# Two transformer layers in one pipeline of 64 jobs with eight equal slots per step, plain fp32 projections in layer two, and a third of the FFN's splitting on GpSimd

## The chip, the cores and the metric

The kernel runs on one core of a Trainium2 chip. The metric is device time in microseconds (us) from the start to the end of one execution, lower is better. Its engines are TensorE (PE in the profile, with PEld for its weight loads), VectorE (DVE), ScalarE (ACT), GpSimd (POOL) and SyncE (SP), which here only issues DMAs. The letter q behind an engine (SPq) stands for its sequencer, where DMAs are issued.

## What is computed

32 sequences of 256 tokens with 256 channels go through two layers, all in fp32. Layer one: adaptive RMS norm, attention with 16 heads of 16 channels and rotary positions, an output projection, a second adaptive norm, and a gated FFN of width 1024. Layer two: adaptive LayerNorm, attention with 16 heads, an output projection, a second adaptive LayerNorm, and no FFN.

```python
# layer one, cut
nx = _ada_rmsnorm(x, time_emb, w_norm1, ...)
q, k, v = nx @ wq + bq, nx @ wk + bk, nx @ wv + bv      # q, k get rotary positions
probs = softmax(einsum('bshd,bthd->bhst', q, k) / 4)
x = x + einsum('bhst,bthd->bshd', probs, v) @ wo + bo
nx = _ada_rmsnorm(x, time_emb, w_norm2, ...)
x = x + (gelu(nx @ w_gate) * (nx @ w_up)) @ w_down
# layer two, cut
h = _sln(hidden, w, ...)
q, k, v = split(h @ Wqkv.T + bqkv)
out = (softmax(q k) / 16) v @ Wp.T + bp
h1 = out + hidden
return _sln(h1, w, ...) + h1
```

## The kernel before

The orders of all engines are written out by hand, with semaphores between them. A layer is a software pipeline over the 32 sequences. Step i of it works on several of them at once: q, k and v of sequence i+1, the scores of i, the transposed scores, the exponentials and the product with v of i-1, the output projection and the second norm of i-2, and in layer one the FFN of i-2 and i-3. The two layers are two such pipelines, one after the other, with a stretch by hand between them in which the last FFN work of layer one is woven into the first steps of layer two. Layer two's input is read back from DRAM (`mid`).

**Products.** A fp32 operand is split into a high part, rounded to fp32r, and a low part, the rest. `exact` (lines 349 to 356) makes one product from three fp32r matmuls: high times high, low times high, high times low. The weights are split once, the activations in every step: the high part is a copy, the low part a subtraction (`norm_low`, `attn_low`, `qk_lower`, `hid_lower`). The FFN's `hid_lower` (line 872) runs on VectorE.

**Scores.** For each of eight slots of two heads, `scores` (line 393) writes `s_pair`, of which there is one; `maxima` (line 753) on VectorE takes the row maxima, and frees it. `scores_t` (line 407) computes the scores again, transposed, with the maxima as one more row, `exps` on ScalarE takes the exponentials, `pv` (line 420) multiplies by v. The operands lie in `stack`, in which each head has its high and low parts on 48 partitions, so that one matmul makes the split product. `build_stack` (line 1421) fills half of a stack, for four slots, by six DMAs of 128 KB on SyncE's queue, from `qk_hl`; slot 0 waits for the first half (`stack0`), slot 4 for the second (`stack1`). There are three stacks (`RING = 3`). `max_rows` (line 1432) writes the row of maxima by two small DMAs. In layer one, `swap` (line 1415) moves q and k by four DMAs for the rotary sum, which GpSimd and VectorE share (`rope_sum`, `times_cos`).

**The order in a step.** In layer one the eight slots come first (`first_part`), with some of the dense work in them, and then `second_part`: most of the FFN's products without any slot between them. In layer two everything lies in the eight slots. SyncE's queue is one list per step and works in order: an entry that waits holds those behind it. For layer two (lines 1461 to 1476) it is: x, the row of the second norm, the store, first half of the next stack, rows of maxima, the residual input (`load_res`), second half of the next stack, rows of maxima.

Of the kernel before, what the change touches and what calls it, by code (L numbers as in the profile page):

```python
# [13 lines left out]
P = 128  # L14
B = 32
# [52 lines left out]
class Events:  # L68


    def __init__(self, sem, layer):
        self.x_loaded = sem(f"x_loaded{layer}")
        self.res_loaded = sem(f"res_loaded{layer}")
        self.stored = sem(f"stored{layer}")
        self.stack0 = sem(f"stack0{layer}")
        self.stack1 = sem(f"stack1{layer}")
        self.rows0 = sem(f"rows0{layer}")
        self.rows1 = sem(f"rows1{layer}")
        self.s_made = sem(f"s_made{layer}")
        self.maxed = sem(f"maxed{layer}")  # L80
        self.t_made = sem(f"t_made{layer}")
        self.exped = sem(f"exped{layer}")
        self.pv_made = sem(f"pv_made{layer}")
        self.o_taken = sem(f"o_taken{layer}")
        self.o_turned = sem(f"o_turned{layer}")
        self.o_normed = sem(f"o_normed{layer}")
        self.a_turned = sem(f"a_turned{layer}")
        self.a_high = sem(f"a_high{layer}")
        self.a_low = sem(f"a_low{layer}")
        self.out_made = sem(f"out_made{layer}")  # L90
        self.res_rowed = sem(f"res_rowed{layer}")
        self.res_added = sem(f"res_added{layer}")
        self.msA = sem(f"msA{layer}")
        self.rstdA = sem(f"rstdA{layer}")
        self.scaledA = sem(f"scaledA{layer}")
        self.turnedA = sem(f"turnedA{layer}")
        self.affineA = sem(f"affineA{layer}")
        self.highA = sem(f"highA{layer}")
        self.lowA = sem(f"lowA{layer}")
        self.msB = sem(f"msB{layer}")  # L100
        self.rstdB = sem(f"rstdB{layer}")
        self.scaledB = sem(f"scaledB{layer}")
        self.qk_made = sem(f"qk_made{layer}")
        self.qk_biased = sem(f"qk_biased{layer}")
        self.qk_high = sem(f"qk_high{layer}")
        self.qk_low = sem(f"qk_low{layer}")
        self.v_made = sem(f"v_made{layer}")
        self.v_taken = sem(f"v_taken{layer}")
        self.m_turned = sem(f"m_turned{layer}")
        self.m_taken = sem(f"m_taken{layer}")  # L110
        self.link = sem(f"link{layer}")
        if layer == 0:
            self.swapped = (sem(f"swapped0{layer}"), sem(f"swapped1{layer}"))
            self.turnedB = sem(f"turnedB{layer}")
            self.affineB = sem(f"affineB{layer}")
# [22 lines left out]
def build_program(nc, x, w_all, w_small, vecs, condT, rows, tables, out):  # L138
    mid = nc.dram_tensor("mid", (B, S, D), F32, kind="Internal").ap()
    gs_rows = nc.dram_tensor("gs_rows", (B, 2 * D), F32, kind="Internal").ap()  # L140
    with ExitStack() as ctx:
# [14 lines left out]
        with nc.sbuf_tensor("stage0", [P, WCOLS], F32) as stage0:  # L156
            pass
# [1434 lines left out]
```

## Time and profile before

| | us |
|---|---|
| median of 3 runs | 2031.01 (2026.89 to 2040.22) |
| the profiled execution | 2032.76 |
| its span in the trace | 2030.9 |
| TensorE busy (matmuls) | 1832.9, 90% of the span |
| VectorE busy | 1472.1, 72% |
| ScalarE busy | 1193.3, 59% |
| GpSimd busy | 516.9, 25% |
| granted TensorE clock, mean | 0.965 of full speed |

The span runs from the first to the last instruction. An engine's busy time is the union of its instructions. Matmuls are pipelined and the profile lets each one last until its result is written, so rows of matmuls overlap, and the distance from one start to the next tells their cost better than their duration. A granted clock of 1.00 is 2.4 GHz, 0.50 is 1.2 GHz.

### The profile page before, as it was taken

What the parts mean: (1) busy time and instruction counts of PE and PEld (TensorE: products, weight loads), DVE (VectorE), ACT (ScalarE), POOL (GpSimd) and SP (SyncE); (2) the same over time, 40 slices, a digit from 0 to 9 for tenths busy, and PEclk for the clock granted to TensorE, in tenths of its full rate; (3) what the DMA queues carried; (4) which work ended last, traced back from release to release, by engine and by line L of the source; (5) the groups of instructions that cost most, each with busy time, mean ns of one, the idle gap of its engine ahead of it and who ended that gap; (6) DMA issues with size and microseconds to landing.
All of it is one profiled execution on the core that took longest, in us unless ns stands there. A gap on an engine that the chain in (4) does not pass through costs nothing.

```text
span 2030.9 us, 48922 instructions
## 1 busy us (share of the span) xinstructions
PE 1832.9 (90%) x17232; PEld 1493.7 (74%) x17232; DVE 1472.1 (72%) x2701; ACT 1193.3 (59%) x1963; POOL 516.9 (25%) x457
## 2 busy tenths in 40 slices
PE   5689999899999999999999999978999999999995
PEld 4478788788878877887887887876666666666663
DVE  5666767667676767667676766457898888989884
ACT  3345555555555555555555555536767777777773
POOL 4212221221222122112212211101232323333333
PEclk8689999999999999999999999999999999999998
DMA  6554453354344434444543543146878788887872
GB/s 184 84 74 74 78 81 67 67 85 74 69 77 79 71 69 79 80 69 73 85 71 67 81 72 58 43 63 105 139 127 136 126 137 127 136 133 127 135 123 61
DMA packets 168420, 187.25 MB, mean 92 GB/s; under 512 B 20994, under 2 KB 138290, under 8 KB 167636
## 3 DMA queue, kind: packets, MB, share of 16 engines
q1 hardware_dynamic: 168276, 185.06, 53.6%
q8 instruction: 123, 2.02, 0.5%
q14 instruction: 21, 0.17, 0.0%
HBM read 49.60 MB, written 16.84 MB: 33 GB/s over the span
## 4 chain that ended last, share of the span: by engine, by line
PE 61%; issue 15%; DVE 12%; DMA 5%; SPq 3%; POOL 2%; ACT 1%; DVEq 0%; POOLq 0%; ACTq 0%
PE d_bank L353 15%; PE d_bank L354 12%; PE d_bank L355 12%; PE s_pair L403 7%; PE o_bank L427 7%; DVE mx L759 5%; PE d_bank L359 4%; PE t_pair L416 3%; DMA gated<-qk 3%; SPq L1418 2%; DVE qk_hl L855 2%; DMA stack<-qk_hl 1%; POOL rstdb L1317 1%; SPq L1428 1%; ACT qk L1105 1%
## 5 line engine op out<-in xcount | busy, mean ns | idle before, releaser
L759 DVE TENSOR_REDUCE mx<-s_pair 128x4 f32<-128x1024 f32 x512 | 626.7, 1224 | 202.7 <-PE s_pair L403 197.0
L1073 ACT ACTIVATE probs<-t_pair 128x1024 f32<-128x1024 f32 x512 | 524.3, 1024 | 413.3 <-PE t_pair L416 409.1
L403 PE MATMUL s_pair<-stack 48*128 48x256 f32 x2048 | 264.7, 338 | 141.4 <-DVE mx L759 100.2
L403 PEld LDWEIGHTS s_pair<-stack 48*128 48x128 f32 x2048 | 157.4, 190 | 226.6 <-DVE mx L759 120.8
L427 PE MATMUL o_bank<-probs,val 128*17 128x256 f32 x4096 | 277.0, 389 | 17.7 <-ACT oT L1081 17.7
L353 PE MATMUL d_bank<-nbh,wh 128*128 128x256 f32 x992 | 291.5, 294 | 0.7 <-ACT nf L1088 0.7
L354 PE MATMUL d_bank<-nbh,wl 128*128 128x256 f32 x992 | 279.5, 282 | 0.0
L355 PE MATMUL d_bank<-nbl,wh 128*128 128x256 f32 x992 | 279.1, 281 | 0.0
L1317 POOL TENSOR_TENSOR rstdb<-msb,mhalf 128x2 f32<-128x2 f32 x64 | 44.5, 695 | 681.7 <-DVE msb L783 517.4
L416 PE MATMUL t_pair<-stack 49*128 49x256 f32 x2048 | 209.2, 283 | 4.8 <-ACT probs L1073 4.6
L353 PEld LDWEIGHTS d_bank<-nbh,wh 128*128 128x128 f32 x992 | 187.3, 189 | 15.8 <-issue 8.9
L354 PEld LDWEIGHTS d_bank<-nbh,wl 128*128 128x128 f32 x992 | 187.6, 189 | 0.0
L355 PEld LDWEIGHTS d_bank<-nbl,wh 128*128 128x128 f32 x992 | 187.2, 189 | 0.0
L427 PEld LDWEIGHTS o_bank<-probs,val 128*17 128x17 f32 x4096 | 95.6, 98 | 110.0 <-ACT oT L1081 18.6
L869 DVE TENSOR_TENSOR gated<-gated,d_bank 128x512 f32<-128x512 f32 x124 | 85.3, 688 | 120.2 <-PE d_bank L355 99.5
L1317 POOL TENSOR_TENSOR rstda<-msa,mhalf 128x2 f32<-128x2 f32 x64 | 44.8, 699 | 491.0 <-DVE msa L786 274.8
L416 PEld LDWEIGHTS t_pair<-stack 49*128 49x128 f32 x2048 | 161.8, 191 | 8.4 <-ACT probs L1073 5.6
L1140 ACT ACTIVATE hid_h<-gated 128x512 fp32r<-128x512 f32 x128 | 80.4, 628 | 147.0 <-DVE gated L869 147.0
L353 PE MATMUL d_bank<-nah,wh 128*128 128x256 f32 x512 | 159.3, 311 | 0.0
L353 PE MATMUL d_bank<-wh,hid_h 128*128 128x256 f32 x496 | 151.4, 305 | 0.8 <-DVE hid_l L874 0.8
L874 DVE TENSOR_TENSOR hid_l<-gated,hid_h 128x512 fp32r<-128x512 f32 x128 | 88.4, 690 | 82.6 <-ACT hid_h L1140 82.5
L354 PE MATMUL d_bank<-nah,wl 128*128 128x256 f32 x512 | 148.1, 289 | 0.0
(143 smaller groups left out, 4121.8 us busy)
## 6 DMA issues: line engine op xcount, KB each, us to landing
stack<-qk_hl SPq DMA_DIRECT2D x768, 128.0 KB, 4.7
x_in<-in_x SPq DMA_DIRECT2D x32, 256.0 KB, 4.3
qk_sw<-qk SPq DMA_DIRECT2D x128, 64.0 KB, 2.0
gated<-qk SPq DMA_DIRECT2D x128, 64.0 KB, 2.0
x_res<-in_x SPq DMA_DIRECT2D x32, 256.0 KB, 3.0
mid<-x_ffn SPq DMA_DIRECT2D x32, 256.0 KB, 2.3
x_in<-mid SPq DMA_DIRECT2D x32, 256.0 KB, 3.7
x_res<-mid SPq DMA_DIRECT2D x32, 256.0 KB, 3.6
```

The costliest lines, as they stand in the source:

```text
L353: mm(o, ah, bh, start=start and k == 0, stop=False, skip_group_check=True)
L354: mm(o, al, bh, start=False, stop=False, skip_group_check=True)
L355: last = mm(o, ah, bl, start=False, stop=stop and k == n - 1, skip_group_check=True)
L359: return mm(o, a, ident[:, :], start=True, stop=True, is_transpose=True)
L403: last = mm(s_bank[par][:, q * S:(q + 1) * S], stack[p0:p0 + ROWS, r, sl, 0, q * P:(q + 1) * P], stack[p0:p0 + ROWS, r, sl, 1, :], start=T ...
L416: last = mm(t_bank[par][:, k * S:(k + 1) * S], stack[p0:p0 + ROWS + 1, r, sl, 1, k * P:(k + 1) * P], stack[p0:p0 + ROWS + 1, r, sl, 0, :], ...
L427: last = mm(o_bank[32 * j:32 * j + HD + 1, 0:S], val[:, r, k, 4 * g + j, :], probs[:, g % 2, k, j, :], start=k == 0, stop=k == TT - 1, ski ...
L759: V.tensor_reduce(mx[:, half, :, s::HALF].rearrange("p q c -> p c q"), s_pair[:, :, :].rearrange("p c (q k) -> p c q k", q=TT), AX_X, ALU. ...
L869: V.tensor_tensor(gated[:, p % 2, :, :], gated[:, p % 2, :, :], o[:, :].rearrange("p (t n) -> p t n", t=2), ALU.mult).then_inc(n.multed, 1)
L874: V.tensor_tensor(hid_l[:, 2 * p:2 * p + 2, :], gated[:, p % 2, :, :], hid_h[:, 2 * p:2 * p + 2, :].bitcast(F32), ALU.subtract).then_inc(n ...
L1073: A(probs[:, g % 2, :, j:j + 2, :].rearrange("p k j q -> p j k q"), t_pair[:, :, :].rearrange("p c (k q) -> p c k q", k=TT), ACT.Exp, scal ...
L1317: G.tensor_tensor(rstd[which][:, :], ms[which][:, :], mhalf[:, :], ALU.pow).then_inc(done, 1)
```

## The change

- **One pipeline.** The 64 jobs (32 sequences, two layers) go through one pipeline with one set of semaphores. The stretch by hand between the layers is gone: the last FFNs of layer one and the first projections of layer two meet in the same steps.
- **Equal slots.** The work of a step of layer one that stood behind the slots is spread over all eight slots. Banks of PSUM are assigned by a table (`USES`, `ORDER`) instead of by a rotation. A step now also holds the last `pv` of job i-2 and the upper half of the maxima of job i-1, in its slot 0. In layer one the gelus stand in two places, slots 1 and 7.
- **Two stacks instead of three** (`STACKS = 2`), four buffers for v, and the second half of a stack is built at the start of the step that uses it, no longer in the step before.
- **Layer two in plain fp32.** Its q, k, v and output projections are plain fp32 matmuls (`full`) with unsplit weights (`w1`) and activations. The splits of their inputs go; q and k are split straight from PSUM, in quarters (`qk1_higher`, `qk1_lower`). The output projection and the sum with the residual input are made in two halves, in different slots: the second half of the sum (`add1_res`) is in slot 0 of the next step.
- **GpSimd** makes the low half of the FFN's activations (`hid_lower`), four subtractions of 128x512 per step of layer one, between its other work.

```diff
-RING = 3
-FIRST_LOOPED, LAST_LOOPED = 3, 30
-LAST_ITERATION = B + 2
+STACKS = 2
+VALS = 4
+LOOPED = ((4, 28), (36, 60))
+LAST_ITERATION = JOBS + 2
...
+            def full(o, pairs):
+
+                last = None
+                for k, (a, b) in enumerate(pairs):
+                    last = mm(o, a, b, start=k == 0, stop=k == len(pairs) - 1, skip_group_check=True)
+                return last
...
+            def project1_qk(i, L, t, q):
+
+                j, name = i + 1, f"{'QK'[q]}{t}"
+                o = bank_of(1, name)
+                if t == 0 and q == 0:
+                    wait(pe, n.affineA, j, 2, 2)
+                wait_bank(pe, i, L, name, 1)
+                c = (2 * t + q) * P
+                full(o[:, 0:S], [(w(w1, k, c, c + P), nfA[:, k, :]) for k in range(KT)]).then_inc(n.qk_made, 1)
...
+                    if sl == 0:
+                        if on(i - 2, L):
+                            pv(i - 2, (m - 2) % VALS, 3)
+                        if on(i - 1, L):
+                            max_turn(i, L, i - 1, 1)
+                        if on(i - 3, L, 0):
+                            ffn_in(i, L, i - 3, "U0", wh[2], wl[2], n.up_made)
+                            ffn_in(i, L, i - 3, "U1", wh[2], wl[2], n.up_made)
+                        if on(i + 1, L, 1):
+                            project1_v(i, L, 0)
...
+                    if sl == 4:
+                        if on(i, L):
+                            max_turn(i, L, i, 0)
+                        if on(i + 1, L, 0):
+                            project_qk(i, L, 1)
+                        if on(i - 3, L, 0):
+                            ffn_out(i, L, 0, 0)
+                        if on(i + 1, L, 1):
+                            project1_qk(i, L, 1, 0)
+                    if sl == 5:
+                        if on(i + 1, L, 1):
+                            project1_qk(i, L, 1, 1)
+                        if on(i - 3, L, 0):
+                            ffn_out(i, L, 0, 1)
+                            ffn_out(i, L, 1, 0)
...
+                        if on(i - 3, L, 1):
+                            add1_res(i - 3, 1)
+                            sums(i - 3, 1, 1)
...
+            def load_res(j, L):
+                wait(sp, n.res_added, j - 1, 2, 2)
+                sp.dma_start(x_res[:, :, :], source(j, L)).then_inc(n.res_loaded, 16)
...
+            def step(i, m, L, woven=None):
+                if on(i + 2, L):
+                    load_x(i + 2, L)
+                if on(i - 3, L, 1):
+                    load_gs(i - 3)
+                if on(i, L):
+                    stack_free(i)
+                if on(i - 2, L):
+                    load_res(i - 2, L)
+                if on(i, L):
+                    build_stack(i, m % STACKS, 1)
+                if on(i - 1, L):
+                    max_rows(i - 1, (m - 1) % STACKS, 1)
+                if on(i + 1, L, 0):
+                    swap(i + 1, 0)
+                if on(i, L):
+                    max_rows(i, m % STACKS, 0)
+                if on(i + 1, L, 0):
+                    swap(i + 1, 1)
+                if on(i + 1, L):
+                    build_stack(i + 1, (m + 1) % STACKS, 0)
+                if on(i - 3, L):
+                    store(i - 3, L)
```

How the orders move, at the three places of which the prediction speaks. In the rows `x2` is a repetition, and a name in brackets a semaphore that is waited for.

SyncE's queue in the loop of layer two, before, around the residual input. The first six-DMA half of a stack stands ahead of these rows.

```order
L1435 DMA stack<-mxT 2x4x128 [waits m_taken1]
L260 REGISTER_ALU
L1408 ISA [waits res_added1]
L1408 DMA x_res<-mid 128x2x256
L1428 DMA stack<-qk_hl 16x4x512 [waits t_made1,qk_low1]
L1428 DMA stack<-qk_hl 16x8x256 x2
L1428 DMA stack<-qk_hl 16x4x512
L1428 DMA stack<-qk_hl 16x8x256 x2
L262 REGISTER_ALU
L1435 DMA stack<-mxT 2x4x128 [waits m_taken1]
```

The same now:

```order
L213 ISA [waits t_made]
L1289 ISA [waits res_added]
L1289 DMA x_res<-mid 128x2x256
L213 ISA
L1315 DMA stack<-qk_hl 16x4x512 [waits qk_low]
L1315 DMA stack<-qk_hl 16x8x256 x2
L1315 DMA stack<-qk_hl 16x4x512
L1315 DMA stack<-qk_hl 16x8x256 x2
L213 ISA
L1322 DMA stack<-mxT 2x4x128 [waits m_taken]
```

Before, these six DMAs filled the stack of the next step; now they fill the upper half of the stack of the step that is running, and stand behind a residual input that waits for `res_added` of the job three behind.

VectorE in the loop of layer two, before, the stretch with the residual sum (`x_mid`):

```order
L759 TENSOR_REDUCE mx<-s_pair 128x2x2 [waits s_made1,m_turned1]
L759 TENSOR_REDUCE mx<-s_pair 128x2x2 [waits s_made1]
L843 TENSOR_TENSOR x_mid<-d_bank,x_res 128x512 [waits shifted1,res_rowed1,out_made1]
L759 TENSOR_REDUCE mx<-s_pair 128x2x2 [waits s_made1,res_added1]
L771 BN_STATS st6b<-x_mid 128x6 [waits rstdB1]
```

And now, from the start of a step:

```order
L213 ISA [waits m_turned]
L675 TENSOR_REDUCE mx<-s_pair 128x2x2 [waits s_made]
L213 ISA
L777 TENSOR_TENSOR x_mid<-d_bank,x_res 128x256 [waits out_made]
L690 BN_STATS st6b<-x_mid 128x6 [waits res_added]
```

The sum that frees `x_res` now ends behind the first maxima of a step.

GpSimd in the loop of layer one, before (the rotary sum of q0 and k0, then of q1 and k1, then the root of the first norm):

```order
L1327 TENSOR_TENSOR qk_sw<-qk_sw,rope 128x512 [waits swapped00]
L262 ISA
L1330 TENSOR_TENSOR qk<-qk,qk_sw 128x512 [waits coss0,sins0]
L1327 TENSOR_TENSOR gated<-gated,rope 128x512 [waits swapped10]
L262 REGISTER_ALU
L1330 TENSOR_TENSOR qk<-qk,gated 128x512 [waits coss0,sins0]
```

And now:

```order
L1195 TENSOR_TENSOR qk_sw<-qk_sw,rope 128x512 [waits swapped0]
L213 REGISTER_ALU
L1199 TENSOR_TENSOR qk<-qk,qk_sw 128x512 [waits coss,sins]
L213 REGISTER_ALU
L1203 TENSOR_TENSOR hid_l<-gated,hid_h 128x512 [waits h_high]
L213 ISA
L1184 TENSOR_TENSOR rstdb<-msb,mhalf 128x2 [waits scaledB,msB]
```

The fourth `hid_lower` stands behind the first rotary sum.

## Rows read from the trace of the kernel before

**Rows 1.** The page: the span, and the DMA issues of `swap` with us to landing

```profile
span 2030.9 us, 48922 instructions
...
qk_sw<-qk SPq DMA_DIRECT2D x128, 64.0 KB, 2.0
```

**Rows 2.** Busy time by stretch: start:end, length, engines, granted clock, DMA share, GB/s

```profile
0.00:150.24 150.24, 98.28 (x688) 80.96 (x689) 91.87 (x166) 57.10 (x94) 43.69 (x34) 0.80 0.58 116
150.24:1256.72 1106.48, 1040.95 (x9574) 896.48 (x9572) 755.89 (x1390) 627.07 (x1007) 249.40 (x223) 0.98 0.44 74
1256.72:1377.12 120.40, 104.43 (x892) 90.05 (x891) 66.36 (x130) 55.74 (x89) 9.79 (x11) 0.97 0.26 50
1377.12:1979.35 602.23, 559.16 (x5795) 406.60 (x5792) 532.61 (x967) 432.64 (x747) 194.64 (x173) 1.00 0.80 130
1979.35:2030.90 51.55, 30.06 (x294) 19.58 (x290) 25.37 (x50) 20.77 (x29) 19.38 (x17) 0.85 0.27 62
```

**Rows 3.** Groups by line in 150.24 to 1256.72, then 1377.12 to 1979.35: the maxima

```profile
L759 DVE TENSOR_REDUCE mx<-s_pair 128x4 f32<-128x1024 f32 x224 | 274.3, 1224 | 104.3 <-PE s_pair L403 102.7
...
L759 DVE TENSOR_REDUCE mx<-s_pair 128x4 f32<-128x1024 f32 x240 | 293.7, 1224 | 58.9 <-PE s_pair L403 55.4
```

**Rows 4.** Timeline of SyncE's queue, layer two: start, us, line, DMAs issued

```profile
1788.17 3.90 SPq L1428 DMA_DIRECT2D stack<-qk_hl  x6
1792.28 1.17 SPq L1435 DMA_DIRECT2D stack<-mxT  x2
1793.72 0.40 SPq L1408 DMA_DIRECT2D x_res<-mid  x1
```

**Rows 5.** DMA issues at 1791.45 (the sixth of those six), with us to landing

```profile
stack<-qk_hl SPq DMA_DIRECT2D x1, 128.0 KB, 5.3
```

**Rows 6.** Busy time by stretch: the stretch in which their packets move

```profile
1789.20:1796.80 7.60, 7.10 (x69) 5.32 (x69) 7.00 (x19) 5.78 (x12) 1.70 (x3) 1.00 0.97 139
```

**Rows 7.** Timeline of TensorE in layer two

```profile
1787.37 0.50 PE L403 MATMUL s_pair<-stack 48*128 48x256 f32 x4
1788.04 1.06 PE L427 MATMUL o_bank<-probs,val 128*17 128x256 f32 x16
1789.03 0.39 PE L353 MATMUL d_bank<-wh,ath 128*128 128x256 f32 x1
1789.84 0.27 PE L359 MATMUL d_bank<-ident,mx 128*16 128x128 f32 x1
1790.04 0.50 PE L403 MATMUL s_pair<-stack 48*128 48x256 f32 x4
```

**Rows 8.** Timeline of TensorE in the set-up: two plain fp32 products

```profile
30.66 1.03 PE L384 MATMUL o_bank<-stage,oT 128*128 128x256 f32 x4
```

**Rows 9.** Timeline of VectorE in layer two

```profile
1787.37 0.68 DVE L855 TENSOR_TENSOR qk_hl<-qk,qk_hl 128x512 fp32r<-128x512 f32 x1
...
1790.59 1.23 DVE L759 TENSOR_REDUCE mx<-s_pair 128x4 f32<-128x1024 f32 x1 [0.17 <-PE s_pair L403]
...
1796.71 1.57 DVE L855 TENSOR_TENSOR qk_hl<-qk,qk_hl 128x512 fp32r<-128x512 f32 x1
```

**Rows 10.** Timeline of ScalarE in layer two

```profile
1790.82 1.02 ACT L1073 ACTIVATE probs<-t_pair 128x1024 f32<-128x1024 f32 x1 [0.91 <-PE t_pair L416]
...
1792.00 0.25 ACT L1120 ACTIVATE mxT<-d_bank 16x128 fp32r<-16x128 f32 x1
```

**Rows 11.** SyncE's queue in layer one; groups by line and form of GpSimd and ScalarE

```profile
752.54 2.50 SPq L1418 DMA_DIRECT2D qk_sw<-qk  x4
...
L1330 POOL TENSOR_TENSOR qk<-qk,qk_sw 128x512 f32<-128x512 f32 x32 | 40.9, 1278 | 60.5 <-DVE qk L850 60.5
...
L1073 ACT ACT_TABLE_LOAD x31 | 39.8, 1283 | 11.8 <-PE t_pair L416 11.4
```

**Rows 12.** A wait of TensorE at 620 to 627, and the stretch behind it

```profile
PE s_pair L403 <- issue: 2.2, 1, 2.2
...
620.00:629.70 9.70, 7.50 (x53) 7.16 (x52) 6.02 (x9) 4.65 (x6) 0.00 (x0) 0.82 0.03 5
```

More of the change, by code:

```diff
@@ L324, in rope_slots @@
-        def rope_slots(i, stage):
-            if isinstance(i, int) and 0 <= i < 2:
-                return ((9, 11), (12, 14), (13, 15))[stage]
-            return ((6, 8), (9, 12), (10, 13))[stage]
-        def peeled(step, first, last):
-            for i in range(first, last):
-                step(i, i % RING)
-        def looped(eng, step):
-            with eng.Fori(FIRST_LOOPED, LAST_LOOPED - RING + 1, RING) as r:
-                for j in range(RING):
-                    step(r + j, (FIRST_LOOPED + j) % RING)
+                eng.wait_ge(s, j * per + c)
@@ new lines, in wait_bank, with run @@
+        def wait_bank(eng, i, L, name, layer):
+            here = place(name, layer)
+            k = next(u[1] for u in USES[layer] if u[0] == name)
+            for back in range(3):
+                if isinstance(i, int) and i - back < -2:
+                    return
+                for where, bank, j, s, per, c in reversed(uses_of(i - back, L)):
+                    if bank == k and (back or where < here):
+                        wait(eng, s, j, per, c)
+                        return
+        def run(eng, step, first, last):
+            for i in range(first, last):
+                step(i, i % VALS, None)
@@ L342, in build_program, with looped @@
+        def looped(eng, step, layer):
+            first, last = LOOPED[layer]
+            with eng.Fori(first, last - VALS + 1, VALS) as r:
+                for k in range(VALS):
+                    step(r + k, (first + k) % VALS, layer)
         block = ctx.enter_context(nc.Block())
@@ new lines, in bias_row, with scores @@
+                mm(o, ones[0:1, 0:P], bo_row[0:1, layer, :], start=False, stop=True).then_inc(row_made, 1)
+            def scores(j, r, sl):
+                if sl == 0:
+                    wait(pe, n.stack0, j, 96, 96)
+                if sl == HALF:
+                    wait(pe, n.stack1, j, 96, 96)
+                wait(pe, n.maxed, j, SLOTS, sl)
+                for q in range(TT):
+                    for par in range(2):
+                        p0 = 64 * par
+                        last = mm(s_bank[par][:, q * S:(q + 1) * S], stack[p0:p0 + ROWS, r, sl, 0, q * P:(q + 1) * P],
+                                  stack[p0:p0 + ROWS, r, sl, 1, :], start=True, stop=True)
+                last.then_inc(n.s_made, 1)
@@ new lines, in scores_t @@
+            def scores_t(j, r, sl):
+                if sl == 0:
+                    wait(pe, n.rows0, j, 32, 32)
+                if sl == HALF:
+                    wait(pe, n.rows1, j, 32, 32)
+                wait(pe, n.exped, j, SLOTS, sl)
+                for k in range(TT):
+                    for par in range(2):
+                        p0 = 64 * par
+                        last = mm(t_bank[par][:, k * S:(k + 1) * S], stack[p0:p0 + ROWS + 1, r, sl, 1, k * P:(k + 1) * P],
+                                  stack[p0:p0 + ROWS + 1, r, sl, 0, :], start=True, stop=True)
+                last.then_inc(n.t_made, 1)
@@ L617, in _ @@
             net_in(0)
[L618 removed]
+            step(-2, -2 % VALS, None)
             pe.wait_ge(second_in, 16)
             net_out(0)
[L621 to L627 removed]
@@ L974, in _ @@
+            step(-2, -2 % VALS, None)
             dve.wait_ge(first_in, 16 * 3)
```

1828 lines of the change are left out of this document (812 added, 1016 removed).

## The prediction, made before the changed kernel was run

> **What bounds the kernel now.** I read the span first [rows 1], then busy time by stretch [rows 2], cut where steps begin. Eight maxima make a step, so the 224 of layer one are 28 steps and the 240 of layer two 30 [rows 3]: 1106.48 / 28 = 39.5 us and 602.23 / 30 = 20.1 us per step. In layer one TensorE is busy 1040.95 / 28 = 37.2 us of a step, VectorE 27.0, and the DMA engines 44%; TensorE bounds it, with 2.3 us idle. In layer two TensorE is busy 18.6 us of 20.1, VectorE 17.8, and the DMA engines 80%: three resources are near their end. The rest is 150.2 us up to step 3 (set-up and three steps), 120.4 us for the passage between the layers, and 51.6 us for the last step and the tail.
>
> Then I read one stack's way through SyncE's queue, since the change takes the third stack away. Six DMAs take 3.90 us to issue [rows 4], 0.65 each, so the last is issued 3.3 us after the first; it lands 5.3 us later [rows 5]. Half a stack is there **8.6 us after its first issue**. It isn't the queue alone: in this stretch the 16 engines are 97% busy and move 139 GB/s [rows 6]. Before, this time was hidden, since a stack was started a step ahead.
>
> The Trainium skill (DMA: Bandwidth & Descriptors, Bandwidth and Anatomy of one DMA) has it otherwise: copies within SBUF go at the fabric's 435 GB/s behind a fixed cost of about 2.0 us. By it the sixth DMA would land some 2.3 us after its issue and the half stack after 5.6, an estimate from that page; the trace has 5.3 and 8.6, and the sum goes by the trace.
>
> **The change, part by part.**
>
> *Fp32 products in layer two.* The two products of the set-up are four matmuls, and span 1.03 us from the first start to the last end [rows 8]. With 0.39 for the last one's own duration, as the dense matmul at 1789.03 has it [rows 7], they start 0.21 to 0.22 us apart, and a product (two of them) costs 0.43. The split product is three matmuls: six of them take 0.81 [rows 7], 0.40 a product. Sixteen products per step give +0.5 us; with six at the plain distance of 0.12 and no cost of switching it would be +1.2. I take +1, so TensorE has 19.6 us of work. VectorE loses two subtractions of 0.68 [rows 9] and changes two for four short ones; ScalarE loses a copy. Neither bounds.
>
> *Two stacks, and the upper half built in its own step.* This is the main term. Let T0 be the start of slot 0's scores.
> - The maxima start 0.55 after the scores (1790.04 [rows 7], 1790.59 [rows 9]) and take 1.23. Behind them is the half sum, about 0.4 (more than half of the 0.68 of a 128x512 subtraction): 2.2. Only then may SyncE issue `x_res`; 0.1 for the semaphore, 0.67 from it to the next DMA (0.40, and the gap of 0.27 ahead of 1793.72 [rows 4]): 2.9.
> - Half a stack, 8.6, and 0.4 for `x_res` ahead of it on the engines: it lands at **T0 + 11.9**. TensorE comes to slot 4 after four pairs of scores (0.67 each, 1787.37 to 1788.04), two `pv` (0.99), one turn of maxima (0.20) [rows 7], four fp32 products and twelve turns at 0.11: 10.2. It waits 1.7.
> - From slot 4 (T): the turn of the lower maxima is issued at 0.67 + 0.99 = 1.7; ScalarE's exponentials start 0.78 after the scores (1790.04 [rows 7], 1790.82), and from there to the end of the copy of the maxima it is 1.43 [rows 10]: 2.2, and 0.2 for semaphores: 2.4. Two rows of maxima and the gap take 1.44 (1792.28 to 1793.72 [rows 4]): 3.8. Then the lower half of the next stack, 8.6: **T + 12.4**. TensorE is done with slots 4 to 7 after 9.2 and waits 3.2.
>
> Step: 11.9 + 12.4 = 24.3 us. Neither half hides the other, because each is released by scores that wait for the one ahead of it. After a pause of 2.2 us in layer one the granted clock was 0.82 over the 9.7 us around it [rows 12]. The pauses here are 1.7 and 3.2, and some matmuls of slot 0 or 4 will run at 1.2 GHz; +0.3, so **24.6**. Bounds: 23.3 (no clock, no queueing, quick semaphores) and 26.3 (pv, scores and turns ahead of both releases at half clock).
>
> *Layer one, equal slots and GpSimd.* TensorE's work stays 37.2, less some switching between small and large matmuls. What was idle behind the maxima in the first part goes, and two waits come. The rotary chain starts in slot 3: a pair of scores, 12 fp32r matmuls at 0.12 and 0.2 for switching, 2.3; the bias by ScalarE, about 0.9 and a semaphore each way; `swap`, of which the last of four is issued 1.9 behind the first [rows 11] and lands 2.0 later [rows 1]: 7.3. Then three operations of GpSimd at 1.28 [rows 11], sine, sum, and the fourth `hid_lower` behind them: 11.1. TensorE reaches the second half of the down product in slot 5 after slot 3 (0.67, 24 matmuls, 0.6 of switching and small waits: 4.2), slot 4 (0.67, 0.99, 0.20 and 24 matmuls: 4.8) and a pair of scores: 9.7. It waits **1.4**. In slot 1 the turn of o into its second bank waits for the gelu of the third quarter, which stands behind exponentials and a table load of 1.28 [rows 11]: 0.8. Together 2.2, about what goes: **39.5** again. Two more table loads per step (2.6 on ScalarE, 22 busy of 39.5) lie beside TensorE but for that 0.8. Bounds: 38.0 (waits of 0.8) and 41.5. For the upper one: the same subtraction took 0.68 and 1.57 [rows 9], the second while GpSimd worked; two such delays can lie in the chain to the stack.
>
> The Trainium skill (SBUF — State Buffer, SBUF: two separate sides) says a VectorE operation with two SBUF inputs and a GpSimd operation exclude each other for a whole instruction. By it two meetings in the chain would cost up to 1.28 each, an estimate of 2.6 us; the one meeting that rows 9 show cost 0.89.
>
> *The passage and the ends.* It goes: the last FFNs fall into steps 32 to 34. Start to step 3: 150.2, less most of an FFN (72 matmuls of 0.12 are 8.6 us) that moves into step 3 and on, plus the load of `w1` and a second bias row, about 5: 147 (140 to 160). Steps 3 to 33 are 31 at 39.5 = 1224.5; step 34, without the first two gate products, 36; steps 35 to 63 are 29 at 24.6 = 713.4; the tail behind the last scores, 51.6 less a step of 20.1: 31.
>
> Sum: 147 + 1224.5 + 36 + 713.4 + 31 = 2151.9, and 1.9 around the span, **2154**. The profiled execution was 2032.8, 1.8 above the median of the runs, so the change is +121 or 6%. Against before: layer two 29 x 4.5 = +132, the passage about -60 (120.4 less 39.5 and 20.1), and +49 for steps 32 to 34, jobs of layer two at the price of layer one, less the shorter ends.
>
> **Rivals.**
> - *The half stacks arrive in time.* Place: slots 0 and 4 of layer two. For: the page's rate above, and fewer DMAs meet in the queue. Against: 8.6 and 97% [rows 4 to 6]. The loop must fall from 24.3 under 20.4 (19.6 of work and 0.8 idle): half a stack in 6.6 us. Time: 2154 - 29 x 4.2 = 2032, no change. Chance 0.08.
> - *Faster, equal slots pay in full.* Besides that, the wait for `hid_lower` must stay under 0.4: it decides at a rotary chain of 10.1 instead of 11.1. Layer one 37.6, layer two 19.8: 2154 - 31 x 1.9 - 29 x 4.8 = 1956. For: 2.3 us idle per step now. Against: three 1.28s in a row. Chance 0.07.
> - *GpSimd holds VectorE up.* Three delays of 0.9 in the chain to `hid_lower` and the lower half stack instead of none make 42 of a step of layer one: 2154 + 31 x 2.5 = 2232. It decides once two operations of that chain meet GpSimd's. For: 1.57 against 0.68. Against: VectorE has 12 us of slack. Chance 0.07.
> - *The clock stays low in layer two.* Its 19.6 us would be 38: 2154 + 29 x 13.5 = 2546. For: rows 12. Against: 1.00 over its 602 us now, and pauses that are short beside the work between them. Chance 0.03.
>
> **Numbers.** Forecast 0.75, rivals 0.08, 0.07, 0.07 and 0.03. Time 2154. Its own bounds: layer two -38 to +49, layer one -46 to +62, start -7 to +13; two of these together at most, so 2080 to 2235. That range holds the forecast nearly whole and the third rival, 8 in 10. A measurement of this kernel can tell 1% from no change. Faster by over 1%: 0.07; within 1%: 0.08; slower: 0.85.
>
> **What would show it.** TensorE's waits for the DMA `stack<-qk_hl`, at slots 0 and 4 of each step of layer two, 3 and 1.7 us, some 140 in sum; steps of 24.6 between every eighth maxima; SyncE's queue waiting for `x_mid` ahead of `x_res`; a DMA share of 0.65 in layer two; a wait for `hid_l` of 1.4 in slot 5 of layer one. It is wrong if a step of layer two is under 22 (half a stack lands faster, or is released earlier) or one of layer one is outside 38 to 41.5.

## The result, and the profile after

The changed kernel takes **2218.9 us** (median of 4 runs, 2216.2 to 2221.9) against 2034.2 (2026.9 to 2040.2) for the kernel before on the same chip: a ratio of 1.091, 95% interval 1.0868 to 1.0952. It is slower by 9%. The forecast was 2154 in a range of 2080 to 2235: right in the sign, inside the range, and 65 us too low. The experiments ran in sets on other chips, where the kernel before had medians of 2033.6 to 2038.2; versions from different sets are best compared by their ratios to it.

The profiled execution took 2216.2 us. Its stretches are cut at the same places as those of [rows 2]: steps 0 to 2, 3 to 30, 31 to 34, 35 to 62, and the rest. In each row, after the bounds of the window, stand its length and the busy time of each engine, then the granted clock of TensorE, the DMA share and GB/s:

```profile
core 0: us, PE busy (x) PEld busy (x) DVE busy (x) ACT busy (x) POOL busy (x), PEclk, DMA share, GB/s
0.00:148.64 148.64, 90.25 (x581) 71.26 (x581) 81.36 (x155) 51.22 (x83) 40.86 (x33) 0.79 0.53 118
148.64:1311.08 1162.44, 1066.57 (x9580) 921.86 (x9576) 725.43 (x1288) 697.00 (x1065) 399.29 (x337) 0.95 0.39 72
1311.08:1492.43 181.35, 153.83 (x1292) 124.84 (x1288) 84.30 (x163) 95.64 (x145) 33.22 (x30) 0.97 0.30 53
1492.43:2161.74 669.31, 594.07 (x4984) 384.32 (x4980) 486.67 (x945) 395.45 (x642) 179.18 (x167) 0.94 0.61 110
2161.74:2214.40 52.66, 35.66 (x299) 21.08 (x295) 26.01 (x58) 21.86 (x31) 21.76 (x19) 0.80 0.28 67
```

Layer one is 1162.44 / 28 = **41.5 us** per step (39.5 before), layer two 669.31 / 28 = **23.9** (20.1 before). The granted clock is 0.95 and 0.94 where it was 0.98 and 1.00 [rows 2].

**Layer two.** One step on TensorE: slot 0, the `pv` behind it, slot 4, and the next slot 0. Then SyncE's queue in the same step:

```profile
start us, us, engine line op out<-in xcount [idle before <-releaser]
1753.32 0.80 PE L334 MATMUL s_pair<-stack 48*128 48x256 f32 x4 [2.13 <-DMA stack<-qk_hl]
...
1754.47 1.91 PE L358 MATMUL o_bank<-probs,val 128*17 128x256 f32 x16
...
1765.03 0.50 PE L334 MATMUL s_pair<-stack 48*128 48x256 f32 x4
...
1777.18 0.79 PE L334 MATMUL s_pair<-stack 48*128 48x256 f32 x4 [2.10 <-DMA stack<-qk_hl]
```

```profile
1755.94 0.37 SPq L1289 DMA_DIRECT2D x_res<-mid  x1
1756.42 3.81 SPq L1315 DMA_DIRECT2D stack<-qk_hl  x6
1760.37 8.04 SPq L1322 DMA_DIRECT2D stack<-mxT  x4
1768.53 3.88 SPq L1315 DMA_DIRECT2D stack<-qk_hl  x6
```

Slot 0 waits 2.1 us for the lower half of its stack. Slot 4 doesn't wait in this step: the upper half, issued at 1756.42, lands 7.7 later, at 1764.1, 0.9 ahead of it. (In the median of 26 steps it lands 11.1 behind slot 0 and slot 4 comes 11.8 behind it.) In the loop the waits of TensorE are these (in total, times, longest):

```profile
PE s_pair L334 <- DMA stack<-qk_hl: 57.8, 30, 2.2
PE d_bank L292 <- DVE qk_hl L795: 10.9, 26, 0.5
```

Of these 30 waits, 26 are at slot 0, some 2.1 us in each step, and 4 at slot 4, 3.8 us in sum. The granted clock in the step above (the last three figures are clock, DMA share and GB/s):

```profile
1753.30:1757.50 4.20, 4.18 (x29) 2.28 (x29) 1.99 (x3) 1.57 (x3) 0.00 (x0) 0.60 0.29 91
1757.50:1775.08 17.58, 17.17 (x150) 11.46 (x149) 15.53 (x31) 12.19 (x20) 6.42 (x6) 1.00 0.61 97
```

Behind the pause the first 4.2 us run mostly at the lower of the two clock levels, 1.2 GHz: the `pv` takes 1.91 instead of the 1.06 of [rows 7]. So from slot 0 to slot 4 it is 11.7 us, not the 10.2 that the prediction added up.

That is so in 24 of the 27 steps from 36 to 62, with pauses of 1.9 to 2.2. Behind three pauses (2.3, 2.1 and 1.9) the clock stayed at full, and there TensorE came to slot 4 before the upper half had landed, and waited 0.2, 1.2 and 1.8 us. (The fourth of those waits, 0.5 us, had a late landing.) One of the three:

```profile
1945.12 0.51 PE L334 MATMUL s_pair<-stack 48*128 48x256 f32 x4 [2.13 <-DMA stack<-qk_hl]
...
1956.66 0.50 PE L334 MATMUL s_pair<-stack 48*128 48x256 f32 x4 [1.24 <-DMA stack<-qk_hl]
...
1945.10:1949.30 4.20, 4.18 (x41) 2.83 (x42) 2.88 (x4) 2.51 (x5) 0.00 (x0) 1.00 0.34 100
```

So two things lie side by side between slot 0 and slot 4: the landing, 11.1, and the work at a lowered clock, 11.7.

**Layer one.** The wait that leads is

```profile
PE d_bank L283 <- POOL hid_l L1203: 72.5, 28, 3.2
```

and in the step at 896.65 it comes about so (SyncE's swap, VectorE's cosine, GpSimd's three operations, TensorE, and the windows behind):

```profile
914.37 3.46 SPq L1302 DMA_DIRECT2D qk_sw<-qk  x4
...
919.28 0.69 DVE L782 TENSOR_TENSOR qk<-qk,rope 128x512 f32<-128x512 f32 x1 [1.70 <-DMA qk_sw<-qk]
...
919.33 1.78 POOL L1195 TENSOR_TENSOR qk_sw<-qk_sw,rope 128x512 f32<-128x512 f32 x1 [7.07 <-DMA qk_sw<-qk]
921.19 1.26 POOL L1199 TENSOR_TENSOR qk<-qk,qk_sw 128x512 f32<-128x512 f32 x1
922.41 1.27 POOL L1203 TENSOR_TENSOR hid_l<-gated,hid_h 128x512 fp32r<-128x512 f32 x1
...
923.82 0.55 PE L283 MATMUL d_bank<-wh,hid_h 128*128 128x256 f32 x1 [3.13 <-POOL hid_l L1203]
...
923.82:928.00 4.18, 4.18 (x22) 4.18 (x23) 2.22 (x3) 0.00 (x0) 1.90 (x2) 0.59 0.00 0
928.00:938.21 10.21, 10.21 (x100) 8.87 (x98) 4.83 (x8) 6.68 (x11) 2.17 (x2) 1.00 0.83 156
```

The fourth `hid_l` had its input from ScalarE long before: GpSimd was idle for 7.07 us with it queued behind the rotary sine, which waited for the swap. And again a clock of 0.59 for 4.2 us behind the pause. The clock fell so behind 26 of the 28 such pauses; behind the other two, of 2.2 us each, it stayed at 1.00.

**The passage.** Steps 31 to 33 take 48.1, 47.9 and 47.9 us. The second of them, and what TensorE waited for in it (its first four rows):

```profile
1359.17:1407.07 47.90, 39.53 (x334) 32.25 (x330) 21.76 (x44) 24.71 (x38) 8.73 (x8) 0.96 0.29 50
...
PE d_bank L283 <- DVE qk_hl L795: 2.1, 1, 2.1
PE d_bank L283 <- DVE atl L756: 1.8, 1, 1.8
PE d_bank L296 <- DVE qk_hl L795: 1.3, 1, 1.3
PE d_bank L296 <- DVE x_mid L764: 0.9, 1, 0.9
```

TensorE is idle for 8.4 us of it, in small waits that VectorE and ScalarE end.

### The profile page after: what moved, and what is told of

The parts are those of the page before. It is cut to its first block, busy times and chain, and to the rows that moved or that the text cites. A ratio compares the mean times of both kernels' runs of the same rounds, so it can differ in the third digit from the quotient of the medians.

```text
span 2214.4 us, 47923 instructions
## 1 busy us (share of the span) xinstructions
PE 1940.4 (88%) x16720; PEld 1523.4 (69%) x16720; DVE 1403.8 (63%) x2605; ACT 1261.2 (57%) x1964; POOL 674.3 (30%) x585
## 4 chain that ended last, share of the span: by engine, by line
PE 39%; issue 24%; DMA 10%; POOL 7%; SPq 7%; ACT 6%; DVE 5%; POOLq 0%; ACTq 0%; DVEq 0%
DMA stack<-qk_hl 9%; PE d_bank L283 6%; PE o_bank L358 6%; PE d_bank L292 5%; SPq L1315 5%; PE s_pair L334 5%; PE d_bank L285 5%; PE d_bank L284 5%; POOL hid_l L1203 5%; PE d_bank L296 4%; PE t_pair L347 3%; SPq L1322 1%; DVE gated L810 1%; ACT probs L968 1%; ACT nfA L991 1%
## 5 line engine op out<-in xcount | busy, mean ns | idle before, releaser
L283 PE MATMUL d_bank<-nbh,wh 128*128 128x256 f32 x1024 | 306.0, 299 | 2.5 <-ACT nfA L991 2.2
L358 PE MATMUL o_bank<-probs,val 128*17 128x256 f32 x4096 | 291.9, 405 | 0.1
L285 PE MATMUL d_bank<-nbl,wh 128*128 128x256 f32 x1024 | 290.8, 284 | 0.0
L1203 POOL TENSOR_TENSOR hid_l<-gated,hid_h 128x512 fp32r<-128x512 f32 x128 | 163.8, 1280 | 338.0 <-ACT hid_h L1067 338.0
L283 PE MATMUL d_bank<-wh,hid_h 128*128 128x256 f32 x512 | 170.4, 333 | 81.0 <-POOL hid_l L1203 72.5
L283 PEld LDWEIGHTS d_bank<-nbh,wh 128*128 128x128 f32 x1024 | 196.7, 192 | 19.8 <-issue 14.8
L283 PEld LDWEIGHTS d_bank<-wh,hid_h 128*128 128x128 f32 x512 | 116.4, 227 | 100.8 <-issue 100.7
L1199 POOL TENSOR_TENSOR qk<-qk,qk_sw 128x512 f32<-128x512 f32 x64 | 81.8, 1278 | 314.1 <-DVE qk L782 312.2
L284 PE MATMUL d_bank<-wh,hid_l 128*128 128x256 f32 x512 | 162.7, 318 | 0.0
L285 PE MATMUL d_bank<-wl,hid_h 128*128 128x256 f32 x512 | 162.6, 318 | 0.0
L1195 POOL TENSOR_TENSOR qk_sw<-qk_sw,rope 128x512 f32<-128x512 f32 x64 | 94.2, 1472 | 214.6 <-DMA qk_sw<-qk 214.6
```

What stands on the lines that cost most here:

```text
L283: mm(o, ah, bh, start=start and k == 0, stop=False, skip_group_check=True)
L284: mm(o, al, bh, start=False, stop=False, skip_group_check=True)
L285: last = mm(o, ah, bl, start=False, stop=stop and k == len(pairs) - 1, skip_group_check=True)
L358: last = mm(o_bank[32 * h:32 * h + HD + 1, 0:S], val[:, v, k, 4 * g + h, :], probs[:, g % 2, k, h, :], start=k == 0, stop=k == TT - 1, ski ...
L1195: G.tensor_tensor(qk_sw[:, t, :, :], qk_sw[:, t, :, :], rope[:, 1:2, :].broadcast_to([P, 2, S]), ALU.mult).then_inc(n.sins, 1)
L1203: G.tensor_tensor(hid_l[:, 2 * p:2 * p + 2, :], gated[:, p, :, :], hid_h[:, 2 * p:2 * p + 2, :].bitcast(F32), ALU.subtract).then_inc(n.h_l ...
```

## The experiments

Each kernel was timed beside the kernel before; ratios are to that. Experiments 1 to 3, 5 and 6 start from the changed kernel (2 holds 1), 4 joins 2 and 3, and 7 to 11 build on 4.

**1. The upper half first.**

```
 step(i, m, L) of SyncE, layer two:
-  load_res(i - 2)
   build_stack(i, m % STACKS, 1)
   max_rows(i - 1, ..., 1)
+  load_res(i - 2)
```

> The changed kernel, but in layer two SyncE issues the upper half of a stack ahead of x_res, and x_res behind the upper maxima; nothing else. Theory (the forecast's main step: two half stacks in a chain, each released by a wait in SyncE's queue): the upper half no longer waits for x_mid, so it lands before slot 4. From slot 0 to slot 4 only TensorE's work is left, 10.2 us by the forecast's sum, and from slot 4 to the next slot 0 the trace of the changed kernel has 1777.18 - 1765.03 = 12.15: 22.3 instead of 23.9 per step, 29 x 1.6 = 46 less, 2173 us. Rival, the engines' rate alone bounds (DMA share 0.61, a half stack takes 8 us wherever it starts, and now meets the other one): 23.9 stays, 2219.

Measured: **2211.7 us**, ratio 1.0859 (1.0831 to 1.0886), 7 us less; 23.8 per step. SyncE now issues the upper half at 1750.96, 2.5 us ahead of slot 0 (1753.49), where it was 3.1 behind, and it lands 8.7 behind slot 0. The waits at slot 4 are gone, those at slot 0 stay:

```profile
1750.96 3.87 SPq L1317 DMA_DIRECT2D stack<-qk_hl  x6
...
PE s_pair L334 <- DMA stack<-qk_hl: 55.4, 26, 2.2
```

The premise fell, not the queue's rule. The clock now falls behind all 27 pauses, so slot 0 to slot 4 takes 11.7 in all of them: where the landing no longer holds TensorE, the lowered clock still does. Moving the upper half alone gives 2 us over the loop.

**2. Both halves first.**

```
 step(i, m, L) of SyncE, layer two, besides edit 1:
+  build_stack(i + 1, (m + 1) % STACKS, 0)
   max_rows(i, m % STACKS, 0)
-  build_stack(i + 1, (m + 1) % STACKS, 0)
```

> As the run before it, and in layer two the lower half of the next stack is issued ahead of this job's lower maxima too. Theory: it waits for the subtraction of K0 alone, about 2.0 us behind slot 4's scores instead of 3.5, and lands 10.6 behind them: 10.2 + 10.6 = 20.8 per step, another 29 x 1.5 = 44 less, 2130 us. Rival, the maxima's rows, now behind six DMAs, come late for the transposed scores of slot 0 and give it back: 22.3 stays, 2173.

Measured: **2159.2 us**, ratio 1.0597 (1.0562 to 1.0633); 21.9 per step. TensorE at slots 4 and 0, and SyncE's issue of the lower half between them:

```profile
1747.39 0.50 PE L334 MATMUL s_pair<-stack 48*128 48x256 f32 x4
...
1750.75 3.88 SPq L1317 DMA_DIRECT2D stack<-qk_hl  x6
...
1759.44 0.50 PE L334 MATMUL s_pair<-stack 48*128 48x256 f32 x4 [1.38 <-DMA stack<-qk_hl]
```

In this step the release came hardly earlier, 3.4 us behind slot 4 (3.5 in experiment 1), and slot 4 to slot 0 is still 12.05; on the mean the release is 2.9 behind, and slot 4 to slot 0 takes 11.55 instead of 12.2. More went on the other side of the loop: slot 0 to slot 4 takes 10.2 us (1737.16 to 1747.39) instead of 11.7. The pause at slot 0 is 0.8 to 1.4 instead of 2.1, and the granted clock over the loop is 0.99:

```profile
1518.58:2088.36 569.78, 520.46 (x4632) 341.09 (x4628) 467.79 (x885) 365.66 (x598) 167.66 (x156) 0.99 0.76 121
```

So a pause of 2.1 us costs 1.5 more behind it in most steps. Behind 25 of these 27 shorter pauses the clock stayed at 1.00; behind two, of 1.40 and 1.41, it fell to 0.59, and slot 0 to slot 4 took 11.8 there too. The release was late for another reason, on VectorE: K0's low half (L795) stood behind the moments, of which one operation met GpSimd, and the maxima of slot 4:

```profile
1748.04 1.16 DVE L706 TENSOR_SCALAR msa<-mva 128x2 f32<-128x2 f32 x1
1749.12 1.21 DVE L675 TENSOR_REDUCE mx<-s_pair 128x4 f32<-128x1024 f32 x1
1750.25 0.47 DVE L795 SCALAR_TENSOR_TENSOR qk_hl<-d_bank,vec,qk_hl 128x256 fp32r<-128x256 f32 x1
```

The first of these rows decides it. In 10 of 26 steps that operation took 0.17 us, and the release came 2.4 to 2.5 us behind slot 4; where it took 1.0 to 1.3, the release came 3.2 to 3.5 behind.

**3. The fourth `hid_l` ahead of the rotary sum.**

```
 step(i, m, L) of GpSimd:
+  hid_lower(i - 3, 3)
   rope_sum(i + 1, 0)
-  hid_lower(i - 3, 3)
```

> The changed kernel, but GpSimd makes the fourth hid_l ahead of the rotary sum of the first half instead of behind it; nothing else. Theory: TensorE's wait of 2.6 us for hid_l in slot 5 goes, and with it part of the half clock behind it (matmuls at 0.21 instead of 0.12 for 4.6 us): a step of layer one is 37.9 instead of 41.5, 28 x 3.6 = 101 less, 2118 us. Rival one, the clock stays as it is: only the 2.6 goes, 2219 - 28 x 2.6 = 2146. Rival two, the rotary sum now waits 1.3 longer and with it the lower half stack, and TensorE waits at slot 0 instead: 2219.

Measured: **2134.9 us**, ratio 1.0477 (1.0449 to 1.0505); layer one 38.6 per step, 2.9 less. The wait for `hid_l` isn't among TensorE's waits any more; the clock of layer one is 0.99, and two smaller waits came, of which this one leads:

```profile
147.64:1229.27 1081.63, 1036.93 (x9580) 885.26 (x9576) 692.62 (x1288) 697.16 (x1065) 405.63 (x336) 0.99 0.42 77
...
PE d_bank L296 <- DVE xn L713: 12.4, 12, 2.1
```

Neither 2.6 (the wait alone) nor 3.6: clock and wait both came back, and the new waits took a part (0.4 per step here, 0.2 for the stack).

**4. The three edits together.** 

> The three edits of the runs before it together: in layer two both half stacks issued ahead of what stood before them, in layer one the fourth hid_l ahead of the rotary sum. Theory: the two layers don't share a step, so the gains add: 2219 - 90 - 101 = 2028 us, level with the kernel before the change (2034). Rival, the passage between the layers and the tail take part of it back: above 2050.

Measured: **2077.1 us**, ratio 1.0200 (1.0174 to 1.0225): 142 less than the changed kernel, and 60 + 84 by the two runs alone. They add. The 2028 was too low by what edits 2 and 3 had missed, not by the passage: steps 31 to 34 take 182.8 (181.4 in the changed kernel).

**5. `hid_l` on VectorE again**, a part of the change undone (on the changed kernel):

```
-GpSimd:  hid_lower(i - 3, 0), ... (i - 3, 3)
+VectorE: hid_lower(i - 3, p) behind gate_up(i - 3, p)   (the last in slot 4, behind add_res)
```

> The changed kernel, but the four subtractions that make hid_l are on VectorE again (0.68 each), each behind a product of the gate; nothing else: this part of the change undone. Theory (what cost time was the fourth one's place in GpSimd's queue, not GpSimd's slower arithmetic): as with hid_l ahead of the rotary sum, 84 us less, 2135. Rival one, GpSimd's operations hold VectorE up besides: below 2125. Rival two, VectorE's 2.7 us more per step meet TensorE's waits for it: above 2150.

Measured: **2138.0 us**, ratio 1.0525 (1.0476 to 1.0574); layer one 38.7 per step.

```profile
148.72:1232.99 1084.27, 1034.17 (x9580) 882.99 (x9576) 771.10 (x1400) 696.57 (x1065) 263.10 (x226) 0.99 0.41 77
```

Against experiment 3 GpSimd has 5 us less per step and VectorE 2.8 more, and the time is nearly the same. What cost some 80 us was the place of one operation in a queue, not the engine that makes it.

**6. Half of each product of layer two left out**, so this kernel computes something else (on the changed kernel):

```
-  for k, (a, b) in enumerate(pairs):
+  for k, (a, b) in enumerate(pairs[:1]):      # in full()
```

> The changed kernel, but every plain fp32 product of layer two runs over the first half of its contraction only (that part of the computation is left out): 8 matmuls per step instead of 16, 3.5 us of TensorE's work, 1.7 of them in slots 0 to 3. Theory: the loop is work from slot 0 to slot 4 (11.7 us in the changed kernel) and the chain of the lower half from there (12.15). The work falls to 9.9, but the upper half lands 10.8 behind slot 0 (1764.1 - 1753.3) and takes over: 10.8 + 12.15 = 23.0 per step instead of 23.9, 28 x 0.9 = 26 less, 2193 us. Rival one, TensorE's whole work bounds: 20.4 per step, 2120. Rival two, it isn't in the loop at all: 2219.

Measured: **2211.5 us**, ratio 1.0884 (1.0836 to 1.0932), 1.0910 for the changed kernel; still 23.9 per step, and steps 31 to 34 are 6 us shorter. Over the loop (waits, then a window), and at one slot 4:

```profile
PE s_pair L334 <- DMA stack<-qk_hl: 86.3, 39, 3.3
...
1511.59:2133.80 622.21, 500.29 (x4213) 299.50 (x4213) 453.43 (x884) 358.76 (x598) 166.69 (x156) 0.86 0.63 111
...
1763.32 0.50 PE L334 MATMUL s_pair<-stack 48*128 48x256 f32 x4 [1.03 <-DMA stack<-qk_hl]
```

Here is slot 4's wait, 11.3 us behind slot 0 (1752.06), as the prediction had it: with less work ahead of it TensorE meets the upper half's landing, in 14 of 26 steps. In 11 of the other 12 slot 0 to slot 4 takes 11.6 to 12.9 all the same, with no wait at slot 4 but at a clock of 0.63 to 0.71. Slot 0's wait grows to between 2.5 and 3.3, as less work stands in that half too, and the clock of the loop falls from 0.94 to 0.86. So TensorE's work fell by 3.5 us per step at full clock, and longer pauses and a lower clock took all of it back. The run shows that there is nothing to gain from less work beside these stacks. What the plain fp32 products cost against the split ones it doesn't show.

**7. K0's low half early.** On the three edits:

```
 step(i, m, L) of VectorE, layer two:
   slot 3:  sums(i + 2, 0, 0), sums(i + 2, 0, 1)
+           qk1_lower(i + 1, 0, 1)
-           moments(i + 2)
   slot 4:  maxima(i, 4)
+           moments(i + 2)
-           qk1_lower(i + 1, 0, 1)
```

> The run with all three edits (2077 us), and in layer two VectorE makes the low half of K0 in slot 3, right behind ScalarE's high half, instead of in slot 4 behind the moments of the next input and a maxima; the moments go behind that maxima. Theory: the lower half stack is what slot 0 waits for (32.1 us in 26 steps, 1.2 each, in the run with both halves first), and its release is VectorE's subtraction, which started 3.4 us behind the end of K0's product. Made 2.5 us earlier the wait goes: 21.9 - 1.2 = 20.7 per step, 2077 - 28 x 1.2 = 2043 us. Rival, the copies' engines (DMA share 0.76) set the pace: 21.9 stays, 2077.

Measured: **2041.7 us**, ratio 1.0062 (1.0024 to 1.0100); 20.5 per step. The lower half is issued 0.7 us behind slot 4 (1655.73, slot 4 at 1655.04) and the stack wait is gone from the loop. That 2043 came out is in part luck. By the ratios the edit gave 28 us and not 34, and the kernel before was 4.6 us faster in this set of runs. In the profiled executions the steps of the loop gained 36, and steps 31 to 33 lost 6.5 (151.8 in sum). The likely cause of the loss, not traced: VectorE now waits for K0 in slot 3 with an FFN's work queued behind.

**8. K1's low half early as well.**

```
 slot 5:  qk1_lower(i + 1, 1, 0)
+         qk1_lower(i + 1, 1, 1)
          [moments, scale_x]
-         qk1_lower(i + 1, 1, 1)
```

> As the run before it, and VectorE makes the low half of K1 directly behind that of Q1, ahead of the scaling of the input (in the steps between the layers ahead of the moments and the scaling of the middle row). Theory: TensorE's wait for this subtraction in slot 5 (14.9 us in 25 steps, 0.6 each) goes, and the 2.1 us of each of the three steps of 48 us: 28 x 0.6 + 3 x 2.1 = 23 less, 2020 us. Rival, the turn of the scaled input comes later by the same and takes it back: 2043.

Measured: **2033.1 us**, ratio 1.0010 (0.9985 to 1.0035), the kernel before to within the measurement. The loop stays at 20.5 and its wait for the subtraction at 10.9 us in 26: it was not K1's. It falls in slot 5 ahead of the output projection, whose bank Q1 had (experiment 9 tests this). The gain came from the passage (steps 31 to 33: 140.8 in sum, 11 less).

**9. Q1's low half early**, and K0's back behind the maxima in steps 31 to 34:

```
   slot 4:  scale_x(i - 3, 1)
+           qk1_lower(i + 1, 1, 0)
   slot 5:  maxima(i, 5)
-           qk1_lower(i + 1, 1, 0)
```

> The run before with K0's and K1's low halves early (2033 us), and in layer two VectorE makes Q1's low half at the end of slot 4 instead of behind the maxima of slot 5; in the steps between the layers K0's low half goes back behind the maxima of slot 4. Theory: TensorE's one wait left in layer two's loop is for that subtraction, whose bank the output projection takes (10.9 us in 26 steps, 0.4 each): 20.6 - 0.4 = 20.2 per step, 11 less, and 3 less between the layers, 2019 us. Rival, the maxima of slot 5 come 0.5 later and the scores of slot 6 wait for them instead: 2030.

Measured: **2010.6 us**, ratio 0.9890 (0.9850 to 0.9930): **faster than both kernels**, by 1.1% against the kernel before. 19.9 per step, and TensorE is busy for 99% of the loop at full clock:

```profile
1422.20:1938.91 516.71, 513.66 (x4632) 343.67 (x4628) 436.28 (x885) 365.54 (x598) 170.01 (x156) 1.00 0.79 133
```

Steps 31 to 33 take 136.6 in sum. The gain per step was 0.7 instead of 0.4. The likely rest are the weight loads of the same product, which had waited for the same subtraction up to 0.8 us.

**10. The turn of the middle row later** (on 8).

```
-  slot 5:  x_turn(i, L, i - 2, "TB", ...)
+  slot 6, behind the scores and pv:  x_turn(i, L, i - 2, "TB", ...)
```

> The run with K0's and K1's low halves early (2033 us), and TensorE turns the scaled middle row (TB) behind the scores of slot 6 instead of at the end of slot 5; nothing else. Theory: the wait for VectorE's scaling in layer one (12.9 us in 10 waits, and 4.6 ahead of the weight loads) is one for GpSimd's root behind the rotary sum; 1.6 us later it is made: 17 less, 2016 us. Rival, the second normal's split comes late for the first gate product in slot 7, or ScalarE's exponentials of slot 6 behind it: 2033 or more.

Measured: **2034.6 us**, ratio 0.9989 (0.9969 to 1.0009); layer one 38.6, as in 8. The wait for `xn` is gone, and this one, which was 7.6 us in 9 waits in experiment 8, is there instead:

```profile
PE s_pair L334 <- DMA stack<-qk_hl: 20.9, 17, 2.2
```

The rival's kind of case, at another place than it named. Why the lower half comes later behind this edit wasn't traced.

**11. Edits 9 and 10 together.** 

> The two edits of the runs before it together, on the run with K0's and K1's low halves early. Theory: the gains lie in different steps and add: 2033 - 14 - 17 = 2002 us, 1.5% faster than the kernel before the change. Rival, they share the passage, or either gives nothing: 2016 to 2033, no difference to the kernel before.

Measured: **2017.5 us**, ratio 0.9902 (0.9869 to 0.9935). Layer two keeps its 19.9; layer one is 38.9 against 38.6 in 9. Against the kernel before it is as fast as 9, within the intervals. The turn's place gives nothing: the rival's range holds, though not its "no difference to the kernel before".

## Why the prediction was right in its sign and too low in its time

By stretches, forecast and measured in the profiled execution: start 147, 148.6; steps 3 to 30 at 39.5 are 1106, measured 1162.4 (**+56**); steps 31 to 33 are 118.5, measured 143.9 (**+25**); step 34, 36 and 37.5; steps 35 to 62 at 24.6 are 689, measured 669.3 (**-20**); the last step and the tail 55.6, 52.7. The sum of the differences is +62, and 2154 + 62 is the 2216 measured.

- **Two half stacks in a chain** (24.3, and 0.3 for the clock). The lower half is right in place and size: T + 12.4 by the sum, 12.15 measured, held by queue, maxima and 8.5 us of copies. The term for slot 4 failed. The upper half lands at T0 + 11.1 in the median (10.4 to 12.2) instead of 11.9: its first copy is issued at 2.9 as summed, and the copies take 8.3 instead of 9.0. The work up to slot 4 takes 11.7 instead of 10.2, by the clock. Work and landing had changed places, and that the sum came out alike is luck: both numbers were near 11.8. Experiment 1 shows it: taking the upper half's wait out of the queue gave 2 us over the loop. So the waits for stacks were 58 us, not the 140 that the prediction named as a mark. The wait at slot 4 is there where the clock stays at full (three steps) and in 14 of 26 steps of experiment 6.
- **The sum for the work up to slot 4** (10.2). The terms that the prediction names for it give 7.9 with 0.43 for each of the four products. Each of them is a pair with four matmuls, as in [rows 8], and takes about 1.0; with that the sum is 10.3, and 10.2 is what experiment 2 measures at full clock. The total was right, its wording not.
- **The clock.** +0.3 per step was mis-sized: it is 1.5 (11.7 against 10.2, experiments 1 and 2). [Rows 12] had the effect, a clock of 0.82 over 9.7 us, which is some 1.7 us of loss (an estimate: 0.18 of 9.7). The Trainium skill (TensorE: Matmul & The Clock Gate, HAM oscillation — how this bites in real kernels) has it that waits for DMAs in a loop can send the array back to half its clock each time round; the trace agrees, with some 0.60 over the 4.2 us behind 24 of 27 pauses of 1.9 to 2.3, and 1.00 behind 25 of 27 pauses of 0.8 to 1.4 in experiment 2.
- **The wait for `hid_l` in layer one** (1.4, 39.5 per step). The mechanism, its slot and its releaser were right, and experiments 3 and 5 show it. Its size was 2.6 on the mean. In the step shown the chain from slot 3 (911.11) is: bias at 913.5 as summed, the four swaps 2.9 from first to last issue instead of 1.9 (2.6 to 2.9 in 7 of 28 steps, 1.9 in most), landed at 8.2 instead of 7.3, a sine of 1.78 instead of 1.28 (1.50 on the mean), done at 12.6 instead of 11.1. The steps that failed are this size (1.2 too small) and the term behind it: the half clock behind 26 of the 28 pauses was left out. Over layer one the clock that wasn't granted is 1.9 us per step, and 1.0 in the kernel before. The two together, 1.2 and 0.9, are about the 2.0 by which a step was longer than forecast. Layer one lay at the forecast's own upper bound of 41.5, with single steps from 39.1 to 44.1.
- **GpSimd holds VectorE up** (rival, 0.07, 2232). Its time was nearest to the measured one, but its mechanism isn't what cost it: with `hid_l` off GpSimd the time is the same as with it at another place in its queue. Such meetings exist: the sine beside VectorE's cosine took 1.78, VectorE's scaling beside a sine 1.36 instead of 0.34. By the Trainium skill (SBUF — State Buffer, SBUF: two separate sides), of a VectorE operation with two SBUF inputs and a GpSimd one the second blocks until the first is done; the trace agrees, with 0.5 more on a sine that started at 919.33 and a cosine that ended at 919.97. How much they cost in the changed kernel no run separates. In experiment 2, where one stood in the release of the lower half, they delayed it by up to 1.0 us.
- **Fp32 products** (+1 of work per step). As work the term was right: in experiment 9, at full clock, TensorE is busy 513.66 us in 26 steps, 19.8 each, and the sum had 19.6, with 18.6 before [rows 2]. As time they don't show: where TensorE bounds the step it is 19.9 with them, and it was 20.1 with the split ones and 1.5 idle.
- **The passage** (39.5 per step of 31 to 33). The step that failed: I gave these steps the price of layer one, with no sum of their own. They mix an FFN of layer one with projections of layer two on three banks, and VectorE's order moves them: their sum was 143.9, 151.8, 140.8 and 136.6 as three of its operations moved (the changed kernel, 7, 8 and 9). TensorE's work counts there too: with half of each product left out (6) it was 139.3.
- **The half stacks in time; faster** (rivals, 0.08 and 0.07). Both needed a loop of 20 us. They are experiments 7 to 9 in layer two: the two stacks alone don't forbid it, the order of three queues did. Layer one never came to the 37.6 that the second rival wanted.
- **The range.** By the prediction's own bounds, two at once, it would be 2070 to 2265, not 2080 to 2235. The measured time lies in both.

What stays open: what decides whether the clock falls behind a given pause, why layer one's steps still vary from 37.0 to 41.5 in experiment 9, and why moving the turn brought later stacks.

## What to carry to other kernels

When a double buffer is made one shorter, sum the loop that each of its halves closes, both the landing and the work up to it, and test them apart: where two sums lie within 10%, as 11.1 and 11.7 here, shortening one alone gives next to nothing. Then follow the release back through every in-order queue it stands in; here three subtractions and the moments on VectorE, one subtraction on GpSimd and three places in SyncE's queue were worth 208 us, and no engine's work changed. A pause of TensorE in each step must be priced with the clock behind it: here 2.1 us of pause cost 1.5 more.

## What the runs showed of the hardware

- The clock behind a pause: at slot 0 of layer two, pauses of 1.9 to 2.3 us left a granted clock of some 0.60 over the next 4.2 us in 24 of 27 steps of the changed kernel; in experiment 1 all 27 pauses, of 1.6 to 2.2, did. Pauses of 0.8 to 1.4 left 1.00 in 25 of 27 steps of experiment 2 and in all 27 of experiment 4. There was no sharp edge: pauses of 1.40 were followed by either, and so were pauses of 2.2. The loss was some 1.5 to 1.7 us, nearly as long as the pause itself.
- Half stacks land in 8.5 us whether TensorE waits for them or not (8.4 to 9.0 over the changed kernel's 64 lower halves, 8.5 in the median); upper halves varied from 7.6 to 9.4 in layer two, and took 11.2 in the median when issued 2.4 us before a lower half had landed, as in experiment 1.
- VectorE's scaling of 128x256 (one SBUF tensor and a scalar per partition as inputs) took 1.34 to 1.37 us in the 29 of 64 cases in which it overlapped GpSimd's rotary sine, and 0.34 to 0.35 in the other 35. The first row below is the mean of both kinds in layer one, the second the same operation on another tensor, which never met the sine:

```profile
L713 DVE TENSOR_SCALAR xn<-x_mid,rstdb 128x256 f32<-128x256 f32 x56 | 45.4, 851 | 22.9 <-POOL rstdb L1184 22.9
L713 DVE TENSOR_SCALAR x_in<-x_in,rstda 128x256 f32<-128x256 f32 x54 | 16.5, 347 | 0.0
```
